# The contract stage moved from 96 to 128 partitions, with its transfers re-cut and its statistics folded in

### Which function is being tuned?

```
x: (2, 96, 256, 256) float32; C = 96 channels, MLP = 192 hidden channels
# layer 0: group norm, windowed attention (gives x2), then a pointwise MLP with a depthwise convolution inside
y   = gelu(layernorm(x2, over channels) @ fc1_w + fc1_b)      # 96 -> 192 channels      (expand)
dw  = gelu(depthwise_5x5(y) + dw_b)                            # per channel             (conv)
y   = y + dw
out = y @ fc2_w + fc2_b + x2                                   # 192 -> 96 channels      (contract)
x   = x + out
# layer 1: group norm of x (mean and variance per image and group of 3 channels), then a clustering layer
x   = x + cluster(groupnorm(x))
```

### What was edited?

Contract: each step's 4 rows and 2 images are cut into four groups (image, row pair) of 32 partitions each; the 96 channels become three slices of 32 in the free dimension. TensorE multiplies with 32 columns of weights at a time, four such column tiles into the four partition groups of a bank. The 192 input channels are loaded as 128 on all partitions (`za`) and 64 twice, once for each row pair, on either half (`zb`). Loads of x and the attention's result and the stores of `x1` become four transfers each, of 32 partitions and three 2 KB runs a partition. Stores are issued by ScalarE, there are three buffers, and the loops are unrolled. The affine stage is gone: its sums over partitions are small matmuls at the end of contract. `hidden` in DRAM has its block index ahead of phase and row, so that expand's store has one run of four rows and conv's load nine runs a partition. Conv's store is issued by ScalarE.

```diff
-        hid6 = e.hid.rearrange("(g c) s r k n -> g c s r k n", g=G)
+        hid6 = e.hid.rearrange("(g c) k s r n -> g c k s (r n)", g=G)
...
-                            sp.dma_start(hid6[g, :, :, r:r + RW, k, :],
-                                         hid[:, o, g].rearrange("c s r b w -> c s r (b w)")).then_inc(stored[o], 16)
+                            sp.dma_start(hid6[g, :, k, :, r * B * PW:(r + RW) * B * PW],
+                                         hid[:, o, g].rearrange("c s r b w -> c s (r b w)")).then_inc(stored[o], 16)
...
-        hid3 = e.hid.rearrange("m s r k n -> m (s r) (k n)")
+        hid3 = e.hid.rearrange("m k s r n -> m (s r) k n")
...
-                    sp.dma_start(hin[:, m].rearrange("p k b w -> p (k b w)"), hid3[bass.ds(c, 1)].squeeze(0)).then_inc(loaded[m], 16)
+                    sp.dma_start(hin[:, m].rearrange("p k b w -> p k (b w)"), hid3[bass.ds(c, 1)].squeeze(0)).then_inc(loaded[m], 16)
...
-                if has(t - 1):
-                    o = (m - 1) % U
-                    after(sp, added, 2, t)
-                    sp.dma_start(z3[bass.ds(t - 1, 1)].squeeze(0), z[:, o].rearrange("p k b w -> p k (b w)")).then_inc(stored[o], 16)
-            pipeline(sp, MLP, U, U, 1, step)
-            for m in range(U):
-                sp.wait_ge(stored[m], 16 * (MLP // U))
+            pipeline(sp, MLP, U, U, 0, step)
...
+                if has(t):
+                    after(act, added, 2, t - 1)
+                    after(act, c_mm, 1, t, 1)
+                    act.nop().then_inc(e.passed, 1)
+                    bias_c = bias[:, t:t + 1] if isinstance(t, int) else bias[:, bass.ds(t, 1)]
+                    nc.scalar.activation(d[:, m % 2], ps[:, m % 2, :, 0:JN * NO], ACT.Gelu, bias=bias_c).then_inc(c_act, 1)
+                if has(t - 1):
+                    o = (m - 1) % U
+                    after(act, added, 2, t)
+                    nc.scalar.dma_start(z3[bass.ds(t - 1, 1)].squeeze(0), z[:, o].rearrange("p k b w -> p k (b w)")).then_inc(stored[o], 16)
+            pipeline(act, MLP, U, 0, 1, step)
+            for m in range(U):
+                act.wait_ge(stored[m], 16 * (MLP // U))
...
@@ stage_contract @@
-    U = 4
-    NT = 4
+    U = 3
     RW = 4
-    HB = RW * W
-    N = B * HB
     CH = H // RW
-    G = MLP // C
+    MA = P
+    MB = MLP - MA
+    J = C // 32
+    PX = 2 * W
     RUN = B * WB
+    Q = 2 * B
...
-        zin = sb("zin", [C, U, G, PH, RW, RUN])
-        xin, ain, res, out = (sb(n, [C, U, B, HB]) for n in ("xin", "ain", "res", "out"))
-        w2 = sb("w2", [C, G, C])
+        za = sb("za", [P, U, PH, RW, RUN])
+        xin, ain, res, out = (sb(n, [P, U, J, PX]) for n in ("xin", "ain", "res", "out"))
...
+        ps = ctx.enter_context(nc.psum_tensor("ct_ps", [P, 2, J, T], F32))
...
-        x4, a4, o4 = (v.rearrange("b c n -> c b n") for v in (e.x, e.attn, e.x1))
-        z6 = e.z.rearrange("(g c) k s r n -> g c k s (r n)", g=G)
+        x5, a5, o5 = (v.rearrange("b (j i) n -> b i j n", j=J) for v in (e.x, e.attn, e.x1))
...
+            for t in range(CH):
                 m = t % U
-                if 0 <= t + U < CH:
-                    after(sp, done, NT, t + 1)
-                    for r0, rows, row, k in pieces(t + U):
-                        r = row - SR * k
-                        for g in range(G):
-                            sp.dma_start(zin[:, m, g, :, r0:r0 + rows, :].rearrange("c s r n -> c s (r n)"),
-                                         z6[g, :, k, :, r * RUN:(r + rows) * RUN]).then_inc(loaded[m], 16)
-                        here, there = slice(r0 * W, (r0 + rows) * W), slice(row * W, (row + rows) * W)
-                        sp.dma_start(xin[:, m, :, here], x4[:, :, there]).then_inc(loaded[m], 16)
-                        sp.dma_start(ain[:, m, :, here], a4[:, :, there]).then_inc(loaded[m], 16)
-                if 0 <= t - 1:
-                    o = (m - 1) % U
-                    after(sp, done, NT, t)
-                    for r0, rows, row, k in pieces(t - 1):
-                        here, there = slice(r0 * W, (r0 + rows) * W), slice(row * W, (row + rows) * W)
-                        sp.dma_start(o4[:, :, there], out[:, o, :, here]).then_inc(stored[o], 16)
+                if t >= U:
+                    after(sp, done, J, t - U + 1)
+                where = halves(t)
+                if t < CH - 1:
+                    _, k, r = where[0]
+                    sp.dma_start(za[:, m].rearrange("c s r n -> c s (r n)"),
+                                 e.z[0:MA, k, :, r:r + RW, :].rearrange("c s r n -> c s (r n)")).then_inc(loaded[m], 16)
+                for h, (row, k, r) in enumerate(where):
+                    if t == CH - 1:
+                        sp.dma_start(za[:, m, :, 2 * h:2 * h + 2, :].rearrange("c s r n -> c s (r n)"),
+                                     e.z[0:MA, k, :, r:r + 2, :].rearrange("c s r n -> c s (r n)")).then_inc(loaded[m], 16)
+                    sp.dma_start(zb[h * MB:(h + 1) * MB, m].rearrange("c s r n -> c s (r n)"),
+                                 e.z[MA:MLP, k, :, r:r + 2, :].rearrange("c s r n -> c s (r n)")).then_inc(loaded[m], 16)
+                    for b in range(B):
+                        g = slice((2 * b + h) * 32, (2 * b + h + 1) * 32)
+                        sp.dma_start(xin[g, m], x5[b, :, :, row * W:(row + 2) * W]).then_inc(loaded[m], 16)
+                        sp.dma_start(ain[g, m], a5[b, :, :, row * W:(row + 2) * W]).then_inc(loaded[m], 16)
...
-                pe.wait_ge(loaded[m], arrived(t, m, G + 2))
-                for s in range(NT):
-                    after(pe, done, NT, t - 1, s + 1)
-                    for k in range(G):
-                        mm = nc.tensor.matmul(ps[:, s, :], w2[:, k, :], zin[:, m, k, :, s, :],
-                                              start=(k == 0), stop=(k == G - 1))
+                pe.wait_ge(loaded[m], arrived(t, m))
+                if has(t - 2):
+                    after(pe, done, J, t - 2, J)
+                for j in range(J):
+                    for g in range(Q):
+                        b, h = divmod(g, 2)
+                        nc.tensor.matmul(ps[g * 32:(g + 1) * 32, t % 2, j, :].rearrange("c (s r i) -> c s r i", s=PH, r=2),
+                                         w2a[:, j * 32:(j + 1) * 32], za[:, m, :, 2 * h:2 * h + 2, b * WB:(b + 1) * WB],
+                                         start=True, stop=False, skip_group_check=True)
+                    for g in range(Q):
+                        b, h = divmod(g, 2)
+                        mm = nc.tensor.matmul(ps[g * 32:(g + 1) * 32, t % 2, j, :].rearrange("c (s r i) -> c s r i", s=PH, r=2),
+                                              w2b[h * MB:(h + 1) * MB, j * 32:(j + 1) * 32],
+                                              zb[h * MB:(h + 1) * MB, m, :, :, b * WB:(b + 1) * WB],
+                                              start=False, stop=True, skip_group_check=True)
                     mm.then_inc(f_mm, 1)
-            pipeline(pe, CH, U, 0, 0, step, tail=U)
+            for t in range(CH):
+                step(t, t % U, lambda k: 0 <= k < CH)
+            for phase in range(2):
+                pe.wait_ge(stat, 4 if phase == 0 else 9)
+                for j in range(J):
+                    mm = nc.tensor.matmul(pm[0:C, 0:B], fold[:, j, :], part[:, j, :], start=(j == 0), stop=(j == J - 1))
+                mm.then_inc(summed, 1)
+                if phase == 0:
+                    pe.wait_ge(stat, 5)
+                    for j in range(J):
+                        mm = nc.tensor.matmul(pm[:, j * B:(j + 1) * B], place[:, j, :], gmean[:], start=True, stop=True)
+                    mm.then_inc(summed, 1)
...
+            for t in range(CH + 1):
+                m = t % U
+                if t < CH:
+                    act.wait_ge(loaded[m], arrived(t, m))
+                    if t >= U:
+                        after(act, done, J, t - U + 1)
+                    for j in range(J):
+                        nc.scalar.activation(res[:, m, j], xin[:, m, j], ACT.Identity, bias=gs[:, j, 1:2],
+                                             scale=gs[:, j, 0:1]).then_inc(scaled, 1)
+                if t:
+                    o = (t - 1) % U
+                    after(act, done, J, t)
+                    for h, (row, _, _) in enumerate(halves(t - 1)):
+                        for b in range(B):
+                            g = slice((2 * b + h) * 32, (2 * b + h + 1) * 32)
+                            nc.scalar.dma_start(o5[b, :, :, row * W:(row + 2) * W], out[g, o]).then_inc(stored[o], 16)
+            for m in range(U):
+                act.wait_ge(stored[m], 16 * Q * len(range(m, CH, U)))
...
+                for j in range(J):
+                    after(dve, f_mm, J, t, j + 1)
+                    nc.vector.tensor_tensor(out[:, m, j].rearrange("c (r i s) -> c r i s", r=2, s=PH),
```

(196 more changed lines are left out.)

### Where does the old version spend its time?

How to read it: one execution, slowest core, us unless ns; L and a number is a source line. 1 busy time by engine, 2 the same in 40 slices (tenths; PEclk the granted TensorE clock), 3 DMA queues, 4 the chain that set the end, 5 groups by cost and what they waited for, 6 DMA issues and landing times. The chain is left out here.

```text
span 9714.1 us, 166508 instructions
## 1 busy us (share of the span) xinstructions
PE 8491.1 (87%) x47619; PEld 4250.7 (44%) x47619; DVE 6046.7 (62%) x11587; ACT 5531.9 (57%) x8674; POOL 1820.9 (19%) x2460
## 2 busy tenths in 40 slices
PE   2979999999999999996888879986766999989998
PEld 1325555555555555552322335542222555545554
DVE  6347777777777777774344446653334777757776
ACT  2976777777777777775888842221112444434444
POOL 0002333333333333332000012223332000000000
PEclk9989999999999999998999999997777999989999
DMA  7653333333333333323888889999997011111110
GB/s 270 201 173 94 115 108 101 103 113 110 102 101 113 114 101 102 109 96 99 197 197 192 197 228 306 307 290 274 285 273 208 26 52 52 39 39 52 52 52 26
DMA packets 1072225, 1376.88 MB, mean 142 GB/s; under 512 B 120994, under 2 KB 892258, under 8 KB 1053346
## 3 DMA queue, kind: packets, MB, share of 16 engines
q1 hardware_dynamic: 1029216, 1263.12, 45.2%
q0 software_dynamic: 30672, 110.12, 4.2%
q10 hardware_dynamic: 12274, 2.96, 0.1%
HBM read 655.98 MB, written 432.93 MB: 112 GB/s over the span
## 5 line engine op out<-in xcount | busy, mean ns | idle before, releaser
L665 DVE TENSOR_REDUCE at_mx<-at_psS 128x2 f32<-128x512 f32 x2888 | 1895.7, 688 | 378.7 <-PE at_psS L487 309.1
L588 ACT ACTIVATE at_pr<-at_psT 128x1024 f32<-128x1024 f32 x1444 | 1439.1, 1022 | 516.6 <-PE at_psT L497 516.6
L487 PE MATMUL at_psS<-at_ks,at_qs 96*128 96x256 bf16 x5776 | 997.9, 274 | 5.4 <-DMA at_ks<-at_parts 3.0
L497 PE MATMUL at_psT<-at_qs,at_ks 98*128 98x256 bf16 x5776 | 873.9, 273 | 97.4 <-DMA at_qs<-at_nmt 97.4
L1263 PE MATMUL ct_ps<-ct_zin,ct_w 96*96 96x512 f32 x1024 | 627.1, 781 | 291.2 <-DVE ct_out L1302 252.4
L1146 PE MATMUL cv_ps<-cv_hin,cv_band 128*128 128x390 f32 x2304 | 779.6, 496 | 87.5 <-POOL cv_band L1134 79.6
L487 PEld LDWEIGHTS at_psS<-at_ks,at_qs 96*128 96x128 bf16 x5776 | 506.5, 98 | 626.9 <-DVE at_mx L665 359.3
L509 PE MATMUL at_psO<-at_pr,at_vs 128*32 128x256 f32 x11552 | 773.0, 385 | 2.1 <-ACT at_pr L588 2.1
L1177 DVE TENSOR_TENSOR cv_z<-cv_d,cv_hin 64x1152 f32<-64x1152 f32 x384 | 539.4, 1405 | 315.5 <-ACT cv_d L1162 309.5
L497 PEld LDWEIGHTS at_psT<-at_qs,at_ks 98*128 98x128 bf16 x5776 | 522.4, 97 | 339.4 <-issue 281.5
L1146 PEld LDWEIGHTS cv_ps<-cv_hin,cv_band 128*128 128x128 f32 x2304 | 427.8, 190 | 439.6 <-POOL cv_band L1134 71.2
(11 more groups left out here) (205 smaller groups left out, 14842.4 us busy)
## 6 DMA issues: line engine op xcount, KB each, us to landing
at_qs<-at_parts SPq DMA_DIRECT2D x2166, 64.0 KB, 2.5
at_ks<-at_parts SPq DMA_DIRECT2D x2166, 64.0 KB, 2.5
hidden<-ex_hid SPq DMA_DIRECT2D x144, 792.0 KB, 9.6
cv_hin<-hidden SPq DMA_DIRECT2D x192, 594.0 KB, 4.8
hidden_sum<-cv_z SPq DMA_DIRECT2D x192, 576.0 KB, 4.4
ct_zin<-hidden_sum SPq DMA_DIRECT2D x126, 768.0 KB, 15.7
at_ys<-y_normed POOLq DMA_DIRECT2D x152, 384.0 KB, 5.0
stats_xin<-x SPq DMA_DIRECT2D x24, 2048.0 KB, 7.1
```

The costliest lines, as they stand in the source:

```text
L487: mm = nc.tensor.matmul(psS[:, u % 2, (h % 2) * TOK:(h % 2 + 1) * TOK], qs[0:KQ, m, h, b * TOK + nt * P:b * TOK + nt * P + P], ks[0:KQ, m, ...
L497: mm = nc.tensor.matmul(psT[:, u % 2, h % 2, kt * TOK:(kt + 1) * TOK], ks[0:KM, m, h, b * TOK + kt * P:b * TOK + kt * P + P], qs[0:KM, m, ...
L588: nc.scalar.activation(pr[:, u].rearrange("p h k n -> p h (k n)"), psT[:, u % 2, :, :], ACT.Exp).then_inc(t_exp, 1)
L665: nc.vector.tensor_reduce(mx[:, 2 * hp:2 * hp + 2, b * 2 + nt], psS[:, u % 2, :].rearrange("p (h k) -> p h k", h=2), AX.X, ALU.max).then_i ...
```

### What were the times without the change?

| | |
|---|---|
| time, median of 3 runs | 9735.52 us (9728.68 to 9740.98) |
| the profiled execution | 9715.73 us, span 9714.1 us |
| TensorE busy | 8491.1 us (87%) |
| VectorE busy | 6046.7 us (62%) |
| ScalarE busy | 5531.9 us (57%) |
| conv, about 5680 to 6526 us of the span | |
| contract, about 6530 to 7444 us of the span | |
| affine, 7446 to 7456 us of the span | |

### Did it help?

Run time went up by 0.91%.

The kernel got slower: 9812.59 us, median of 7 runs (9790.92 to 9850.43), against 9735.52 us before (9704.4 to 9750.2, 7 runs), a ratio of 1.0091 with a 95% interval from 1.0064 to 1.0118. The profiled execution of after took 9848.32 us with a span of 9846.1 us, so it is one of the longer ones, as that of before was one of the shorter ones: the two spans differ by 132 us, the two medians by 77 us.

A forecast was written before the change was run, and what follows sets the result against it. The prediction took the DMA engines to bound conv and contract. From 9735 us it took 115 (contract 110, statistics 5) and added 80 for conv, giving 9700 us, 8 times in 10 between 9540 and 9860.

The forecast's parts named there:

- All 128 partitions should bring at least conv's rate: Contract: using 128 partitions in place of 96 raises 281 GB/s to 320, so 894 us become about 785, 110 us less.
- packet size did not hold contract back: Contract: 281 GB/s with 2.8 KB packets against conv's 305 with 0.8 KB, so packet size is not its limit.
- The way to be slower: Contract's 32-partition transfers move no faster than 96-partition ones, gaining nothing, and conv's short runs cost 100 us: 9830 us.
- Conv's short runs, 80 us.: Conv's load: 1152 runs of 528 bytes replace 128 of 4.7 KB a channel, costing 0.4 us a channel, 80 us.
- TensorE is no matter.: Contract: 3072 matmuls of 32 columns at an estimated 134 ns take 410 us, no loss even if doubled.
- The folded-in statistics, 5 us less.: Contract's end: folding in the affine stage's statistics wins 5 us more.
- Expand, bound by ScalarE, "wins nothing" by its longer store runs.: Expand: ScalarE bounds it, busy 532 of 600 us, so longer store runs win nothing.

### Why was the prediction wrong?

The forecast was 9700 us, faster with a chance of 0.53; the kernel took 9812.59 us. The main cause of the measured outcome is the shape of contract's transfers: x, the attention's result and x1 go four times a step to or from 32 adjacent partitions. With that, contract and its statistics take 1050 us where they took 926, in the two profiled executions (9848 and 9716 us). Cutting the same three transfers of the kernel before into 32 adjacent partitions, and nothing else, made that stage 1149 us and the kernel 9943 us (9755 uncut, measured beside it); with as many transfers of every third partition the stage took 931 us. In the changed kernel, one transfer of 128 partitions in place of four of 32, on the same flat addresses, made it 850 us in place of 1016, and the kernel 9657 us in place of 9825.

- **"All 128 partitions should bring at least conv's rate", 320 GB/s, 110 us less.** This is the step that failed. It took the number of partitions that the tile has for the number that a transfer reaches, so the term of the sum that was to be 110 us less came out as 124 us more. The changed kernel moved 244 GB/s at a DMA share of 1.05, where 276 were moved before at 1.02. Where each transfer does reach 128 partitions, with other pixels but as many bytes, the rate was 307 GB/s, above conv's 305 and short of the 320 of the sum, and the stage was 76 us shorter than before, two thirds of the 115 us forecast. The reading that packet size did not hold contract back was sound: halving the runs of the kernel before cost nothing (928 us for 926). That its 96 partitions did fits the 307 GB/s, but was not varied alone.
- **The way to be slower** named the right transfers, but gave them "no gain" and put the loss into conv. Its 9830 us came near the measured time by luck, and so did the range, 9540 to 9860 us: contract lost 124 us, because a transfer of 32 adjacent partitions is slower than one of 96, not equal to it, and conv lost nothing.
- **Conv's short runs, 80 us.** Measured: conv 4 us shorter, at 304 GB/s for 305 with 1.6 times the packets. The term was sized by a cost for each packet, from 220 ns for a long run, which no row shows, and 30 ns for a short one. Conv's time goes nearly by bytes instead. With its store put back on the queue of the loads conv took 880 us, so on one queue the runs cost 28 us over the 851 of before (18 to 31 over the 848 to 862 of four profiles with long runs), about a third of the forecast, and moving the store to a second queue gave 32 us back. The second queue was left out of the sum.
- **TensorE is no matter.** Right: its 3072 narrow matmuls are busy for 541 us, between the 410 us forecast and its double, and TensorE waits another 508 us for loads.
- **The folded-in statistics, 5 us less.** No gain: from the end of VectorE's last statistics instruction on a row to cluster's first load it is 12.3 us before (7443.7 to 7456.0) and 12.7 after (7574.5 to 7587.2).
- **Expand, bound by ScalarE, "wins nothing" by its longer store runs.** It won 23 us in the profiled pair; in four profiles with the old layout of `hidden` it takes 1160 to 1179 us, in four with the new one 1135 to 1138. ScalarE's idle time before the two activations that wait for TensorE fell from 116 to 97 us, as the DMA share did (0.83 to 0.72) and as TensorE's granted clock rose (0.96 to 1.00). Which of these does it was not tried.
- **Attention, whose code is the same,** ended 34 us later. In four profiles with the old layouts it ends at 4518 to 4535 us, in four with the new ones at 4551 to 4563, and TensorE's wait for the small load of row maxima in it is 97 us before and 128 us after. The cause stays open; with expand's gain it nearly cancels.

So contract's +124 us makes up the 132 us of the profiled pair, and the rest sums to 8 us; the medians differ by 77 us, and no shorter execution was profiled to show which stage is shorter in it. The page called SBUF — State Buffer of the Trainium skill, section "Door 1: The DMA port swizzle", says that DMA bandwidth depends on how many of SBUF's 16 ports the partitions of a transfer reach, and that partitions 0 to 31 reach 8 of them, 0 to 63 the same 8, and 0 to 127 all 16. The runs agree with it in rate (220 GB/s for adjacent 32 mixed with 96-partition loads, 307 for 128) and in that the same 32-partition transfers are as fast as whole ones when they are spread; that it is the ports, and not something else about adjacent partitions, no run here can show. In the pair of runs on the kernel before, adjacent and every third, the DRAM addresses of each transfer change with its partitions; in the changed kernel each transfer takes all 96 channels of an image and is slow nonetheless.

### What carries over to other kernels?

In a stage that the DMA engines fill, look at which partitions each single transfer reaches, not at how many the tile has: splitting a 128-partition tile into four groups that each need a transfer of their own can cost more than the wider tile brings. If the split cannot be avoided, let each transfer's partitions lie spread over the whole range (in the kernel before every third partition was free, 32 adjacent ones cost a quarter of the stage; in the changed kernel, whose groups are 32 adjacent partitions by the column tiles of TensorE's output, spreading was not tried). And before a stage is charged for shorter runs, see whether its rate goes by bytes or by packets: runs half as long cost nothing in contract (928 us for 926), and runs a ninth as long about 3% in conv (880 us for 851).

### What did the runs show of the hardware that was not expected?

- Which 32 partitions a transfer reaches, adjacent ones or every third, moved contract of the kernel before between 1149 and 931 us, with as many transfers, of the same size and runs, over the same DRAM addresses in another grouping, at the same DMA share (1.05 and 1.04, at 220 and 278 GB/s): the share says that the engines are occupied, not that they are moving what they could.
- A second queue for stores helped one stage and not the other: conv 880 us on one queue and 847 on two, at 292 and 304 GB/s, contract 1034 on one and 1050 on two. The Trainium skill, page DMA: Bandwidth & Descriptors, section "Rules for kernel authors", says that spreading transfers over issuing engines does not help bandwidth; conv's runs differ by 4% in rate, and the measurement decides.
- In the kernel after, contract's rate falls within the stage, with nothing changing in the code from step to step. The DMA view's GB/s in 40 slices of 6700 to 7300:

```profile
GB/s 273 275 280 273 268 266 266 268 270 265 267 264 263 266 256 258 253 253 250 240 245 242 237 219 193 220 220 236 238 237 219 224 225 232 222 238 237 192 206 221
```

It starts near the 276 of before and ends near 220. With the stores back on SyncE's queue there is no such fall: in four stretches from 6600, 6760, 6960 and 7160 us (to 7360) that kernel moves 258, 244, 245 and 256 GB/s, the kernel after 276, 265, 228 and 223, with the same mean over 6600 to 7300 (250 and 249). So the second queue changes the course of the rate here and not its mean, in one profile of each; why is open.
